# Keys and values of the second cross attention's first three chunks made during routing and experts, and an opening of 27 turns with one step each

**Profiler page.** How to read it: one execution, slowest core, us unless ns; L and a number is a source line. 1 busy time by engine, 2 the same in 40 slices (tenths; PEclk the granted TensorE clock), 3 DMA queues, 4 the chain that set the end, 5 groups by cost and what they waited for, 6 DMA issues and landing times. The chain is left out here.

```text
span 2232.2 us, 28373 instructions
## 1 busy us (share of the span) xinstructions
PE 1891.0 (85%) x11709; PEld 981.2 (44%) x11710; DVE 1119.5 (50%) x1343; ACT 916.8 (41%) x1208; POOL 73.8 (3%) x84
## 2 busy tenths in 40 slices
PE   6999997562993888999999999999999998984734
PEld 3344444342662322255444444444544444652522
DVE  4755661233112233455554655554755447874467
ACT  2144446121220211165554455553555535652424
POOL 5000000002002000000000000000000000000000
PEclk9899999685996999999999999999999999996856
DMA  5303221104241100000000000000000000000010
GB/s 160 95 10 98 83 86 59 64 13 152 83 159 50 67 19 19 19 10 20 19 10 20 10 11 19 20 10 20 10 10 20 10 10 1 1 1 14 1 38 19
DMA packets 41889, 86.04 MB, mean 39 GB/s; under 512 B 7144, under 2 KB 26219, under 8 KB 40348
## 3 DMA queue, kind: packets, MB, share of 16 engines
q1 hardware_dynamic: 38780, 64.26, 9.4%
q0 software_dynamic: 2976, 19.93, 2.5%
HBM read 66.74 MB, written 12.06 MB: 35 GB/s over the span
## 5 line engine op out<-in xcount | busy, mean ns | idle before, releaser
L1918 DVE TENSOR_TENSOR a_acc<-a_acc,a_slot 128x1024 f32<-128x1024 f32 x216 | 261.5, 1221 | 351.5 <-ACT a_slot L1833 351.4
L1856 DVE TENSOR_REDUCE a_best_c<-a_duo 128x2 f32<-128x1024 f32 x256 | 301.0, 1220 | 185.0 <-PE a_duo L1688 185.0
L1688 PE MATMUL a_duo<-a_keys,a_query 64*128 64x512 f32 x1024 | 245.1, 598 | 32.0 <-ACT a_value L1795 21.7
L1698 PE MATMUL a_duo<-a_query,a_keys 64*128 64x256 f32 x2048 | 256.0, 389 | 6.1 <-DVE a_duo L1909 5.2
L1842 ACT ACTIVATE a_duo<-a_shift 128x1024 f32<-128x1024 f32 x202 | 207.9, 1029 | 126.2 <-DVE a_best_c L1856 118.1
L1833 ACT ACTIVATE a_slot<-a_duo 128x1024 f32<-128x1024 f32 x224 | 217.1, 1021 | 71.2 <-PE a_duo L1698 71.2
L1660 PE MATMUL a_duo<-a_ctxT,a_wk 128*64 128x512 f32 x1024 | 242.0, 596 | 1.1 <-PEq L1502 1.1
L1665 PE MATMUL a_duo<-a_wv,a_ctxT 128*64 128x512 f32 x1024 | 240.4, 592 | 0.0
L1698 PEld LDWEIGHTS a_duo<-a_query,a_keys 64*128 64x128 f32 x2048 | 187.2, 186 | 109.2 <-issue 83.5
L1712 PE MATMUL a_out<-a_slot,a_value 128*64 128x256 f32 x1792 | 218.7, 386 | 5.3 <-ACT a_slot L1833 5.3
L1450 DVE TENSOR_REDUCE b_best<-b_duo 128x2 f32<-128x1024 f32 x128 | 151.1, 1220 | 123.4 <-PE b_duo L1277 123.2
(11 more groups left out here) (343 smaller groups left out, 1645.8 us busy)
## 6 DMA issues: line engine op xcount, KB each, us to landing
a_ctxT<-ctx_t_in SPq DMA_DIRECT2D x32, 512.0 KB, 3.2
b_lead<-ctx_in POOLq DMA_DIRECT2D x8, 1536.0 KB, 7.0
e_win<-L_ffn_W_in_in SPq DMA_DIRECT2D x8, 1024.0 KB, 6.1
b_ctxT<-ctx_t_in SPq DMA_DIRECT2D x8, 512.0 KB, 6.0
b_kp<-b_ku SPq DMA_DIRECT2D x64, 64.0 KB, 2.5
e_wout<-L_ffn_W_out_in SPq DMA_DIRECT2D x8, 512.0 KB, 6.9
b_lead<-mask_1x1xSxS_fk_in POOLq DMA_DIRECT2D x2, 1536.0 KB, 7.4
inputs<-r_zero SPq DMA_DIRECT2D x1, 2560.0 KB, 7.5
```

The source lines that it names most:

```text
L1688: mm = pe.matmul(item_duo(t, q)[:, o * CH:(o + 1) * CH], query[rows, g, b * S + q * P:b * S + (q + 1) * P], keys[rows, g, ch * CH:(ch + 1) ...
L1698: mm = pe.matmul(set_duo(turn(b, k), at)[:, o * 512 + i * S:o * 512 + (i + 1) * S], keys[rows, g, k * P:(k + 1) * P], query[rows, g, b * S ...
L1856: dve.tensor_reduce(best_c[:, ch, first + q:first + q + 5:4], item_duo(t, q)[:].rearrange("p (o n) -> p o n", o=2), AX.X, ALU.max).then_in ...
L1918: dve.tensor_tensor(acc[:, at, :], acc[:, at, :], probabilities(b, k, at), ALU.add).then_inc(summed, 1)
```

**Old kernel.**

| what | us |
|---|---|
| time, median of 3 runs (lowest, highest) | 2238.13 (2234.62, 2239.72) |
| the profiled execution: its own time, its span | 2233.89, 2232.2 |
| busy in the span: TensorE, VectorE, ScalarE, GpSimd | 1891.0, 1119.5, 916.8, 73.8 |
| last counting matmul of routing starts, first transposed rows of the experts start | 528.66, 557.4 |
| indirect DMAs of the scatter, first to last start | 532.7 to 552.1 |
| indirect DMAs of the gather, first to last start | 691.1 to 710.5 |
| first step of the opening, first item behind it | 749.49, 923.17 |

**Task.**

```python
def _L0_ffn_ref(x, Wg, W_in, W_out):            # xf: the 1,024 rows
    probs = jax.nn.softmax(xf @ Wg, axis=-1)
    top_vals, top_idx = jax.lax.top_k(probs, K)
    ...                                         # seats by a running count; rows over C are dropped
    buf = jnp.zeros((E, C + 1, h), x.dtype).at[e_flat, l_flat].set(xk)
    hid = jnp.einsum('ech,ehf->ecf', buf[:, :C], W_in)
    a, g = jnp.split(hid, 2, axis=-1)
    out_e = jnp.einsum('ecf,efh->ech', jax.nn.gelu(a, approximate=False) * g, W_out)
    ...                                         # gathered by seat, weighted with the gates, added

def _L1_xattn_ref(x, context, Wq, Wk, Wv, Wo, bo):
    q = (x @ Wq).reshape(b, n, HEADS, DIM_HEAD).transpose(0, 2, 1, 3)
    k = (context @ Wk).reshape(b, m, HEADS, DIM_HEAD).transpose(0, 2, 1, 3)
    v = (context @ Wv).reshape(b, m, HEADS, DIM_HEAD).transpose(0, 2, 1, 3)
    attn = jax.nn.softmax(jnp.einsum('bhnd,bhmd->bhnm', q, k) * scale, axis=-1)
    out = jnp.einsum('bhnm,bhmd->bhnd', attn, v)
    return out.transpose(0, 2, 1, 3).reshape(b, n, HIDDEN) @ Wo + bo

x = x + _L0_ffn_ref(_layernorm(x, axis=-1), ...)
x = x + _L1_xattn_ref(_layernorm(x, axis=-1), ctx_1024, ...)
```

**Change tried.**

`WideTiles` gets tiles for the keys and values of three chunks and is set up ahead of routing. The context and weights for them are loaded during the layer norm ahead of routing. Their 24 steps are made on TensorE and copied by ScalarE in `route` (one ahead of the logits, three behind them, two behind the counting matmuls) and in `experts` (12 ahead of the first expert, 6 behind the last). The opening keeps the other 32 steps, in 27 turns: two in each of the first five, one in each of the others. In it the two halves of an item have two PSUM tiles of their own and the steps the third. The weights of the queries and the next two chunks are loaded during the layer norm ahead of `wide_queries`, not behind it.

```diff
+HC = 3
+HEAD_STEPS = HC * 8
 class WideTiles:
+        self.keys, self.value = sb("keysA", [P, 4, HC * CH]), sb("valueA", [P, HC * TPC, 512])
+    def load_head(self, sp, ctx_t, w_k, w_v):
+        sp.dma_start(self.wk[:], ...).then_inc(self.head_w_in, 16)
+        sp.dma_start(self.wv[:], ...).then_inc(self.head_w_in, 16)
+        for ch in range(2):
+            sp.dma_start(self.ctxT[ch][:], ctx_t[0, ch]).then_inc(self.head_ctx_in[ch], 16)
+    def load_third(self, sp, ctx_t):
+        for ch in range(2, HC):
+            sp.wait_ge(self.head_made, 8 * (ch - 1))
+            sp.dma_start(self.ctxT[ch % 2][:], ctx_t[0, ch]).then_inc(self.head_ctx_in[ch % 2], 16)
+    def make_head(self, pe, i, bank, back):
+        ch, g, values = i // 8, i % 8 // 2, i % 2
+        pe.wait_ge(self.head_w_in, 32)
+        pe.wait_ge(self.head_ctx_in[ch % 2], 16 * (ch // 2 + 1))
+        if i >= back:
+            pe.wait_ge(self.head_kept, i - back + 1)
+        for k in range(KT):
+            for o in range(2):
+                ...
+        mm.then_inc(self.head_made, 1)
+    def keep_head(self, act, i, bank):
+        act.wait_ge(self.head_made, i + 1)
+        to = self.value[:, ch * TPC + g, :] if values else self.keys[:, g, ch * CH:(ch + 1) * CH]
+        act.activation(to, bank[:], ACT.Copy).then_inc(self.head_kept, 1)
 ...
 def wide_attention(...):
+    made_before = G * HC
+    opening_steps = [step(0, kind, n) for n in range(made_before, INSIDE) for kind in ("keys", "values")]
+    OPEN = ITEMS - 5
+    twice = len(opening_steps) - OPEN
     def opening(n):
-        return n - 1 if n > 0 else None, [step(0, "keys", n), step(0, "values", n)]
+        return n, opening_steps[2 * n:2 * n + 2] if n < twice else opening_steps[max(twice + n, 0):max(twice + n + 1, 0)]
         def item_duo(t, q):
-            return trio[(2 * t + 2 + q) % 3]
+            return trio[(2 * t + 2 + q) % 3 if t >= OPEN else q]
         def page(t, i):
+            if t < OPEN:
+                i = (number[opening(t)[1][i]]) % 2
+                return trio[2][:, i * 512:(i + 1) * 512]
             return step_duo(t)[:, i * 512:(i + 1) * 512]
 ...
-            for n in range(INSIDE):
+            done = 0
+            for n in range(OPEN):
                 item, steps = opening(n)
-                if item is not None:
-                    pe.wait_ge(kept, number[steps[0]])
-                    score(n, 0, item, 0)
-                    if item > 0:
-                        pe.wait_ge(reduced, 2 * item - 1)
-                    score(n, 0, item, 1)
-                if n >= 2:
-                    pe.wait_ge(reduced, 2 * (n - 1))
+                if item >= made_before:
+                    pe.wait_ge(kept, number[step(0, "keys", item)] + 1)
+                for q in range(QT):
+                    if n > 0:
+                        pe.wait_ge(reduced, 2 * item - 1 + q)
+                    score(n, 0, item, q)
                 for i, st in enumerate(steps):
+                    if done >= 2:
+                        pe.wait_ge(kept, done - 1)
                     make(n, i, st)
+                    done += 1
+            pe.wait_ge(reduced, 2 * OPEN)
 ...
+ROUTE_STEPS = 6
+FRONT_STEPS = 12
 def route(...):                                   # TensorE
+            tiles.make_head(pe, 0, head[0], 2)
             pe.wait_ge(w_in, 16)
             ...
             mm.then_inc(logits, 1)
+            for i in range(1, 4):
+                tiles.make_head(pe, i, head[i % 2], 2)
             pe.wait_ge(built, 3 + E)
             pe.wait_ge(step, 11)
             ...
             mm.then_inc(counted, 1)
+            for i in range(4, ROUTE_STEPS):
+                tiles.make_head(pe, i, head[i % 2], 2)
                                                   # ScalarE
+            tiles.keep_head(act, 0, head[0])
             act.wait_ge(step, 3)
             act.activation(pr[:], lg[:], ACT.Exp).then_inc(exped, 1)
+            for i in range(1, ROUTE_STEPS):
+                tiles.keep_head(act, i, head[i % 2])
 def experts(...):                                 # SyncE
                 load_weights(0, u)
+            tiles.load_third(sp, ctx_t)
             sp.wait_ge(scattered, 2 * NT * 16)
                                                   # TensorE; ScalarE copies in the same order
+            for i in range(ROUTE_STEPS, ROUTE_STEPS + FRONT_STEPS):
+                tiles.make_head(pe, i, ps[i % 4], 4)
             turn(0, 0)
+            pe.wait_ge(tiles.head_kept, ROUTE_STEPS + FRONT_STEPS)
             expert(0, 0, None, (0, 1))
             ...
             outs(last, 1)
+            for i in range(ROUTE_STEPS + FRONT_STEPS, HEAD_STEPS):
+                tiles.make_head(pe, i, ps[i % 4], 4)
 def perceiver(...):
+                xn, xnT = normed(s, x, "n2_",
+                                 lambda sp: tiles.load_head(sp, a["ctx_t"], a["L1_xattn_Wk"], a["L1_xattn_Wv"]))
 ...
+                        _, xnT = normed(s, x, "n3_", lambda sp: tiles.load(sp, wq, a["L1_xattn_Wq"], a["ctx_t"],
+                                                                           a["L1_xattn_Wo"], a["L1_xattn_bo"]))
```

More of the change, by code:

```diff
@@ L1482, in __init__, with head_sems, rest, sb @@
         self.wk, self.wv = sb("wk", [P, KT, 512]), sb("wv", [P, KT, 512])
+        self.keys, self.value = sb("keysA", [P, 4, HC * CH]), sb("valueA", [P, HC * TPC, 512])
+    def head_sems(self, c, tag):
+        self.head_w_in, self.head_made, self.head_kept = (c.sem(tag + n) for n in ("head_w_in", "head_made", "head_kept"))
+        self.head_ctx_in = [c.sem(f"{tag}head_ctx_in{i}") for i in range(2)]
+    def load_head(self, sp, ctx_t, w_k, w_v):
+        sp.dma_start(self.wk[:], w_k.rearrange("(k p) n -> p k n", p=P)).then_inc(self.head_w_in, 16)
+        sp.dma_start(self.wv[:], w_v.rearrange("(k p) n -> p k n", p=P)).then_inc(self.head_w_in, 16)
+        for ch in range(2):
[12 more added lines that the diff above has]
+            for o in range(2):
+                at = g * P + o * 64
+                if values:
+                    mm = pe.matmul(bank[o * 64:(o + 1) * 64, :], self.ctxT[ch % 2][:, k, at:at + 64], self.wv[:, k, :],
+                                   start=k == 0, stop=k == KT - 1)
+                else:
+                    mm = pe.matmul(bank[o * 64:(o + 1) * 64, :], self.wk[:, k, at:at + 64], self.ctxT[ch % 2][:, k, :],
+                                   start=k == 0, stop=k == KT - 1)
+        mm.then_inc(self.head_made, 1)
+    def keep_head(self, act, i, bank):
+        ch, g, values = i // 8, i % 8 // 2, i % 2
+        act.wait_ge(self.head_made, i + 1)
+        to = self.value[:, ch * TPC + g, :] if values else self.keys[:, g, ch * CH:(ch + 1) * CH]
+        act.activation(to, bank[:], ACT.Copy).then_inc(self.head_kept, 1)
+    def rest(self, c, s, tag):
+        def sb(n, shape):
+            return s.enter_context(c.nc.sbuf_tensor(tag + n, shape, F32))
         self.wo, self.bo = sb("wo", [P, 4, D]), sb("bo", [1, D])
@@ L1485, in __init__, with load, wide_queries @@
         self.ctx_in = [c.sem(f"{tag}ctx_in{i}") for i in range(2)]
[L1486 to L1492, removed]
+        self.wq_in, self.wo_in = c.sem(tag + "wq_in"), c.sem(tag + "wo_in")
+    def load(self, sp, wq, w_q, ctx_t, w_o, b_o):
+        sp.dma_start(wq[:], w_q.rearrange("(k p) n -> p k n", p=P)).then_inc(self.wq_in, 16)
+        for ch in range(HC, HC + 2):
+            sp.dma_start(self.ctxT[ch % 2][:], ctx_t[0, ch]).then_inc(self.ctx_in[ch % 2], 16)
         sp.dma_start(self.wo[:], w_o.rearrange("(g p) n -> p g n", p=P)).then_inc(self.wo_in, 16)
         sp.dma_start(self.bo[:], b_o.rearrange("(a n) -> a n", a=1)).then_inc(self.wo_in, 16)
-def wide_queries(c, xnT, w_q, scale, HD, tiles, loads, tag):
+def wide_queries(c, xnT, w, scale, HD, tiles, tag):
     nc = c.nc
     G = HD // P
-    w_loaded, q_ready = c.sem(tag + "w_loaded"), c.sem(tag + "q_ready")
+    q_ready = c.sem(tag + "q_ready")
     with ExitStack() as s:
-        w = s.enter_context(nc.sbuf_tensor(tag + "w", [P, KT, HD], F32))
         ps = [s.enter_context(nc.psum_tensor(f"{tag}ps{i}", [P, 512], F32)) for i in range(8)]
@@ L1506, in wide_queries @@
         halves = N // 512
[L1508 to L1511, removed]
         @block.tensor
         def _(pe):
-            pe.wait_ge(w_loaded, 16)
+            pe.wait_ge(tiles.wq_in, 16)
             for half in range(halves):
@@ L1600, in turn @@
     def turn(b, place):
-        return INSIDE + b * (PRE + TILES) + PRE + place
+        return OPEN + b * (PRE + TILES) + PRE + place
     made, kept = c.sem(tag + "made"), c.sem(tag + "kept")
@@ L1613, in sb @@
             return s.enter_context(nc.sbuf_tensor(tag + n, shape, dt))
-        keys, value = sb("keys", [P, G, S2]), sb("value", [P, TILES, HD])
+        keysB, valueB = sb("keysB", [P, G, (CHUNKS - HC) * CH]), sb("valueB", [P, TILES - HC * TPC, HD])
         slot = [sb(f"slot{i}", [P, 4 * S]) for i in range(2)]
@@ L1634, in page, with keys, value @@
```

(83 more changed lines are left out.)

**After the run.** The edit saved 2.9% of the run time.

| | before | after |
|---|---|---|
| median, us | 2238.93 of 4 runs | 2173.07 of 4 runs |
| lowest to highest, us | 2234.62 to 2244.84 | 2169.65 to 2177.49 |
| ratio, with its 95% interval | | 0.971 [0.9689, 0.9731] |
| the profiled execution, its span | 2233.89, 2232.2 | 2177.49, 2174.9 |

What follows compares the result with a forecast made beforehand. The prediction took TensorE to bound the opening, with a wait for ScalarE's copy in every turn. Its terms, -67 opening, -2 queries, +4 routing and -2 first expert, summed to -67 us, so 2171 us, range 2160 to 2187.

Steps and rivals of the forecast that it cites:

- The opening falls by 67 us: Opening of the second cross attention: 173.7 us falls to 107 us with 24 of 56 steps and the wait gone.
- the turn with one step: In the opening: scores 1.92 plus keys step 1.77, at best 3.45 us, say 3.6, for each of 22 turns.
- a turn with two steps: In the opening: about 5.4 us for each of 5 turns, against 6.27 us a turn before.
- The wait for the copy goes: In each opening turn: the wait for ScalarE's copy of the values, with its refill 0.8 us, disappears.
- VectorE does not become the limit: In the opening: VectorE's two reductions take 2.36 us a turn, so TensorE stays the limit.
- The queries start about 2 us earlier: Ahead of the opening: query weights are loaded during the layer norm, so the queries start about 2 us earlier.
- The steps in routing delay the counting matmuls and the end of routing, 4 us: In routing: the steps moved there hold up the counting matmuls and routing's end, adding 4 us.
- Twelve steps ahead of the first expert take some 25 us: Ahead of the experts: 21 us at full clock, some 25 with a slow start, about the length of the scatter.
- it then gains 2 us from a clock nearer full: At the first expert: it starts nearer full clock after the twelve steps, giving back about 2 us.
- Six steps behind the experts are hidden: Behind the last expert: six steps fit in over 20 us where no matmul runs, and are hidden.
- The sum of -67 us: Whole kernel: opening -67, queries -2, routing +4, first expert -2, giving -67 us and 2171 us.
- The way to the other side: Slower case, chance 0.02: all 24 steps on the path at low clock, 84 us against 69 saved, gives 2253 us.

**Why the prediction was right, and where its steps were off.**

The kernel went from 2238.93 to 2173.07 us because the opening of the second cross attention, in which TensorE is the limit, fell from 173.7 to 111.6 us. Two things did that and they add up: the 24 steps made elsewhere (with them alone the opening took 131.6 us and the kernel 2195.28) and the PSUM tiles that no longer change roles (with them alone 153.0 and 2219.33 us). Whichever of the two comes first, the moved steps take 41 to 42 us out of the opening and the fixed tiles 20 to 21.

- *The opening falls by 67 us.* Right in mechanism; the size was 62.0. The mis-sized term is the turn with one step, forecast at 3.6 us and measured at 3.79, which is 4 us over 22 turns; a turn with two steps was forecast at 5.4 us and took 5.50. No row stood behind the 3.6: the intervals read before the change, 1.92 us from an item's scores to the next group and 1.77 for a step, add up to 3.69. And the 1.77 was read where a values step follows the step; in the new turn scores follow it, and they start 1.87 us after it. Steps in a row, as ahead of the first expert (556.79 and 558.51), start 1.72 us apart. So a step with scores behind it takes 0.15 us more than a step with a step behind it; the cause of this was not isolated, and what the change from scores to a step costs can't be told, as no scores stand behind scores in the opening. The scores use the array in two halves of 64 rows, the steps in two halves of 64 columns (64*128 and 128*64 in the timelines). The Trainium skill, page "TensorEngine Tiling (Array Packing)", section "Key Properties" under "Tiling Modes", says that changing the tiling mode drains the engine; the direction of the 0.15 us agrees.
- *The wait for the copy goes, as nothing in a turn needs the copy just made.* Right: the items' idle until ScalarE was 18.8 us in the opening before and 0.8 after. With the old roles and one step a turn it came back, at 0.70 us a turn.
- *VectorE does not become the limit.* Right: its two reductions take 2.36 us of a turn of 3.79.
- *The queries start about 2 us earlier.* Right in direction, too small: they start 3.7 us earlier, the wait for the weights, and the stretch from the layer norm to the opening lost 5.4 us. The rest went with the granted clock, which was 0.68 in the first 5 us of query matmuls before and 1.00 after. What set it stays open: with the steps moved but the old PSUM roles kept, the early loads were the same and it was 0.62.
- *The steps in routing delay the counting matmuls and the end of routing, 4 us.* The counting was not later than before; the end was, though by less, 2.4 us by the start of the scatter. The step ahead of the logits kept TensorE busy, and from the first logit matmul to the copy of the logits the granted clock was 0.93, not 0.54, and they were out 15.7 us behind the layer norm's first statistic, not 18.0. The three steps behind them held the counting matmuls by 2.1 us (wanted at 527.84, started at 529.90), so the counts were there at 25.9 us, against 26.5 before. The delay is the two steps behind the counting, which held the barrier at the end of routing: with these two made at the head of the experts the scatter started 29.8 us behind that statistic, against 32.7 with the change and 30.3 before.
- *Twelve steps ahead of the first expert take some 25 us, and it then gains 2 us from a clock nearer full.* This failed. The twelve steps took 20.8 us (539.60 to 560.42), as the granted clock was 1.00 from their start (539.60 to 544.60), so TensorE was through with them 4.95 us ahead of the rows, and its clock was back at 0.50 when they came; the first 24 expert matmuls took 9.3 us as before. In the one execution with 14 steps there, and no pause, the clock stayed at 1.00 and they took 7.1 us.
- *Six steps behind the experts are hidden.* Nothing speaks against it: the stretch from the first expert to the next layer norm takes 159.5 to 160.8 us in the four executions with them, and 159.1 and 161.9 in the two without.
- *The sum of -67 us.* Measured -65.9; the marks in the two traces give -62.0 - 5.4 + 2.9 = -64.5, and what is left is within what executions of one kernel differ by. The forecast terms were -67, -2, +4 and -2: the opening came out 5 us worse, the queries 3.4 better, and the net of routing and the first expert 0.9 worse, so the closeness of the sum is in part luck: errors of opposite sign cancelled.
- *The way to the other side, all 24 steps on the path at the low clock.* It did not come: the steps made ahead of the first expert delayed it by 2.9 us, and all of that was gone when two of them changed their place.

**What to carry to other kernels.**

Work that fills another stage's idle time is worth its whole price only if it ends neither in front of a barrier that others wait for nor long before the next work of its engine: here the two of 24 steps in front of a barrier delayed the next stage by 2.9 us, and behind a pause of 4.95 us the first expert found the clock at 0.50, not 1.00. When buffers change roles from turn to turn, look for the one wait that this brings each turn; fixed roles took 20.7 us out of an opening with two steps in each turn, and 20.0 out of one with mostly one. Price a group of matmuls from a row where the same kinds of groups stand ahead of it and behind it as after the change: here a step took 1.72, 1.77 or 1.87 us, by what stood next to it.

**What was not expected of the hardware.**

- A step put ahead of other work can make that work faster: the 32 logit matmuls took 3.98 us to the copy of their result behind a step, and 6.63 before, at the low clock. It was 3.8 to 4.0 us in all four executions with the step, and 6.6 and 6.8 in the two without. The timelines of before and after:

```profile
513.72 6.59 PE L2149 MATMUL r_ps<-r_wg,n_xnT 128*128 128x8 f32 x32 [2.56 <-DMA r_wg<-L_ffn_Wg_in]
...
520.35 0.23 DVE L2172 COPY r_lg<-r_ps 128x64 f32<-128x64 f32 x1 [2.82 <-PE r_ps L2149]
```

```profile
519.29 3.94 PE L2222 MATMUL r_ps<-r_wg,n_xnT 128*128 128x8 f32 x32
...
523.27 0.22 DVE L2252 COPY r_lg<-r_ps 128x64 f32<-128x64 f32 x1 [0.58 <-PE r_ps L2222]
```

- Behind a pause of 4.95 us the first expert started at 1.2 GHz (granted clock 0.50), though the 20 us of steps ahead of the pause had run at 1.00; behind pauses of 4.72 and 5.38 us it did so too. In the one execution without a pause it stayed at 2.4 GHz.
